# Edge keys held as eight copies in memory, each read by sixteen partitions of a broadcast

## The diff under test

`key_dram` becomes [8, 96, 128]. The one write repeats each of its 96 rows of 512 B eight times. Each broadcast of 1536 B per partition reads copy 0 for partitions 0 to 15, copy 1 for partitions 16 to 31, and so on. The 192 KB that a broadcast delivers are the same.

```diff
+COPIES = 8
...
-        key_dram = nc.dram_tensor("key_dram", [CH, P], F32, kind="Internal").ap()
+        key_dram = nc.dram_tensor("key_dram", [COPIES, CH, P], F32, kind="Internal").ap()
+
+        def keys_of(k):
+
+            rows = key_dram[:, k * CJ:(k + 1) * CJ, :].rearrange("a c e -> a (c e)")
+            return rows.unsqueeze(1).broadcast_to([COPIES, P // COPIES, CJ * P])
...
                 sp.dma_start(key_row[:, s, :],
-                             key_dram[k * CJ:k * CJ + CJ, :].rearrange("c e -> (c e)").partition_broadcast(P)
+                             keys_of(k)
                              ).then_inc(key_in[s], 16)
...
             pool.wait_ge(key_calc, 1)
-            pool.dma_start(key_dram, erow[:, 0:P]).then_inc(key_out, 16)
+            pool.dma_start(key_dram.rearrange("a k e -> k a e"),
+                           erow[:, 0:P].unsqueeze(1).broadcast_to([CH, COPIES, P])).then_inc(key_out, 16)
```

More of the change, by code:

```diff
@@ L339, in _ @@
             sp.dma_start(key_row[:, 1, :],
-                         key_dram[(FIRST - 1) * CJ:FIRST * CJ, :].rearrange("c e -> (c e)").partition_broadcast(P)
+                         keys_of(FIRST - 1)
                          ).then_inc(key_in[1], 16)
```

## The program it belongs to

```python
w = jax.nn.softplus(edge_type_weights)
mask = jnp.full((N, N), -jnp.inf, dtype=dtype)
mask = mask.at[src, dst].set(w[edge_type - 1])       # a later edge of the same pair wins
diag = jnp.diagonal(mask)
mask = mask.at[idx, idx].set(jnp.where(jnp.isneginf(diag), w[3], diag))
...
scores = jnp.einsum('hnd,hmd->hnm', q2, k2) * scale + mask[None]
```

## The kernel as it stood

| what | value |
|---|---|
| profiled execution: time, span | 499.52 us, 497.7 us |
| TensorE busy | 485.1 us (97%), 2674 matmuls |
| VectorE, ScalarE, GpSimd busy | 350.0, 242.2, 124.8 us |
| chain that ended last | TensorE 75%, DMA 12%, issue 4%, GpSimd 4% |
| `table<-evalue,where` in that chain | 9% (DMA), 4% (GpSimd) |
| 55 to 97 us | TensorE 42.00 of 42.00 us, DMA share 0.71, 182 GB/s |
| VectorE L830 waits for `U<-key_dram` | 2.5 us in all, 4 times |
| last broadcast issued, last scatter | 138.4 us, 173.4 us |

### One profiled run, no edit

One profiled execution on the slowest core, in us unless ns is written; L12 is line 12 of the kernel. 1 busy time (PEld: TensorE's weight loads), 2 busy tenths in 40 slices (PEclk: granted clock), 3 DMA queues, 4 the chain that ended last, 5 costly groups with the idle time before them and its releaser, 6 DMA issues.

```text
span 497.7 us, 7478 instructions
## 1 busy us (share of the span) xinstructions
PE 485.1 (97%) x2674; PEld 450.7 (91%) x2674; DVE 350.0 (70%) x845; ACT 242.2 (49%) x419; POOL 124.8 (25%) x143
## 2 busy tenths in 40 slices
PE   7899999999999997999999999999999999999996
PEld 5799999999998876999999999999998888888885
DVE  4988876767534319678888796968776794488294
ACT  1834333333322415586757585766756452145170
POOL 4136776778767720000000000000000000040100
PEclk9999999999999997999999999999999999999999
DMA  7687867776354462313222223224335933301363
GB/s 237 261 279 225 229 157 190 176 182 174 113 173 139 128 233 84 128 50 121 83 87 86 92 85 122 84 86 128 126 128 210 339 126 128 126 1 43 116 266 126
DMA packets 27641, 73.05 MB, mean 147 GB/s; under 512 B 6242, under 2 KB 10946, under 8 KB 27476
## 3 DMA queue, kind: packets, MB, share of 16 engines
q1 hardware_dynamic: 21396, 63.72, 40.3%
q0 software_dynamic: 4800, 7.45, 4.6%
q10 hardware_dynamic: 1408, 1.40, 0.9%
HBM read 68.52 MB, written 4.03 MB: 146 GB/s over the span
## 4 chain that ended last, share of the span: by engine, by line
PE 75%; DMA 12%; issue 4%; POOL 4%; DVE 2%; ACTq 1%; ACT 1%; POOLq 0%; DVEq 0%
PE PS L1140 28%; PE PS L1150 20%; PE PS L1145 14%; DMA table<-evalue,where 9%; POOL table L412 4%; PE PS L1251 3%; PE PS L1241 3%; PE PS L1231 3%; DMA U<-table 1%; PE PS L1379 1%; PE PS L1128 1%; DMA U<-x 1%; PE PS L1383 1%; DVE U L1116 1%; PE PS L1363 1%
## 5 line engine op out<-in xcount | busy, mean ns | idle before, releaser
L778 DVE TENSOR_TENSOR w_lo<-raw,w_hi 128x1024 fp32r<-128x1024 f32 x86 | 104.7, 1221 | 45.2 <-ACT w_hi L453 45.0
L453 ACT ACTIVATE w_hi<-raw 128x1024 fp32r<-128x1024 f32 x87 | 92.0, 1058 | 75.4 <-PE PS L1150 52.2
L412 POOL DMA_INDIRECT table<-evalue,where x96 | 105.3, 1097 | 45.1 <-issue 23.1
L1140 PE MATMUL PS<-xT_hi,w_hi 128*128 128x384 f32 x336 | 66.9, 340 | 1.4 <-issue 1.4
L1140 PE MATMUL PS<-xT_lo,w_hi 128*128 128x384 f32 x336 | 65.1, 334 | 0.0
L1145 PE MATMUL PS<-xT_hi,w_lo 128*128 128x384 f32 x336 | 65.0, 334 | 0.0
L1140 PEld LDWEIGHTS PS<-xT_hi,w_hi 128*128 128x128 f32 x336 | 58.1, 188 | 1.8 <-issue 1.8
L1140 PEld LDWEIGHTS PS<-xT_lo,w_hi 128*128 128x128 f32 x336 | 58.9, 188 | 0.3 <-DVE xT_lo L784 0.3
L1145 PEld LDWEIGHTS PS<-xT_hi,w_lo 128*128 128x128 f32 x336 | 58.8, 188 | 0.0
L424 POOL DMA_DIRECT2D Q<-rows x1 | 0.6, 557 | 166.0 <-DVE q_lo L883 166.0
L1150 PE MATMUL PS<-w_lo,T_hi 128*128 128x512 f32 x144 | 38.2, 394 | 2.3 <-DVE w_lo L778 2.3
(11 more groups left out here) (229 smaller groups left out, 799.4 us busy)
## 6 DMA issues: line engine op xcount, KB each, us to landing
raw<-weights SPq DMA_DIRECT2D x84, 512.0 KB, 3.5
U<-key_dram SPq DMA_DIRECT2D x32, 192.0 KB, 4.2
mask<-weights SPq DMA_DIRECT2D x9, 512.0 KB, 5.2
table<-Q POOLq DMA_DIRECT2D x4, 576.0 KB, 12.1
V<-conv SPq DMA_DIRECT2D x4, 512.0 KB, 5.3
U<-table POOLq DMA_DIRECT2D x3, 576.0 KB, 7.0
table<-evalue,where POOLq DMA_INDIRECT x96, 4.3
U<-x POOLq DMA_DIRECT2D x1, 1536.0 KB, 7.7
```

The lines of the kernel that those rows point to most:

```text
L412: pool.indirect_dma_start(tables[k % STREAMS], bass.IndirectOffsetOnAxis(ap=where[:, k:k + 1], axis=0), evalue[:, k:k + 1], None, bounds_c ...
L453: act.activation(w_hi[slot][:], raw[slot][:], ACT.Copy).then_inc(hi_ready[slot], 1)
L778: dve.tensor_tensor(w_lo[slot][:], raw[slot][:], w_hi[slot][:].bitcast(F32), ALU.subtract).then_inc(lo_ready[slot], 1)
L1140: pe.matmul(o, w_hi[slot][:, k * P:(k + 1) * P], src[part][:, k, :], start=(k == 0 and part == 0), stop=False)
```

## Expected

The prediction took TensorE to bound the kernel where the change acts. Lighter queues at -0.5 us and the write's delay at +0.5 us summed to no change: 499.0 us, range 496.4 to 501.8 us.

## Measured

The changed kernel takes 511.66 us, the median of 10 runs (506.66 to 514.45), the kernel before 497.48 us in 10 runs. The profiled execution of the changed kernel took 510.21 us and spans 508.4 us, 10.7 us more than the 497.7 us of before. The medians lie 14.2 us apart; the traces explain the 10.7 us of the profiled pair, and what the other runs add to it can't be seen in them.

What follows compares the result with a forecast made beforehand.

Steps and rivals of the forecast that it cites:

- Spread badly over the DMA engines: Strongest slower case: sixteen partitions per copy, landing past 6.9 us, 32 jobs each wait one or two us; about 510 us.
- the 10% that was given to slower: Whole kernel: chance 0.10 of slower by over 1%, beside 0.84 within 1% and 0.06 faster by over 1%.
- its sum: Whole kernel: -0.5 us from lighter queues and +0.5 us from the write's delay, no change.
- no fewer bytes: Broadcasts into SBUF: each still brings 192 KB and lands after 4.2 us.
- the 2.7 us between a broadcast's landing and its first use: Room before the first read at 64.76 us, so a quicker landing shortens no wait of TensorE.
- a gain of perhaps 0.5 us: Scatters before the merge: what lighter queues could do for them, worth perhaps 0.5 us.
- 3.8 us was all that a faster key path could give: TensorE's missing time in two windows: 1.5 us at the start, 2.3 us before a product held up by the merge.
- 768 packets of 46 ns and 4 us to landing: Write before the first broadcast: 768 rows instead of 96, 46 ns per packet, landing 4 us instead of 2.2.
- the room of 3 to 4 us: Fifth weight tile behind the write: room that swallows the write's delay or leaves about 0.5 us of it.

## Afterwards

### Why the prediction was wrong, and what the time went into

The main cause: the broadcasts' new source pattern has eight as its outermost level, and with it each broadcast runs on eight of the sixteen DMA engines. The traces don't name the engine of a packet, but two of their counts point to it. The hardware queue of SyncE carried 21140 packets where it had carried 21396, 8 fewer for each of 32 broadcasts; and while before up to 19 of the broadcasts' packets were under way together, with the change more than 9 were in 0.4% of the time. With four as the outermost level, 12 packets fewer per broadcast and more than 5 under way in 1.4% of the time, the kernel took 518.73 us; with sixteen outermost and the same eight copies, 503.61 us; with eight outermost but one copy, written as before, 510.76 us; with the eight-copy write and the old read, 500.66 us. So the loss follows the outermost level; the write and the copies are not needed for it. What remains with sixteen outermost, 0.7% (0.3 to 1.1%), has no cause shown.

The Trainium skill has this rule in "DMA: Bandwidth & Descriptors", "Why a DMA increments its semaphore by 16 and not by 1": the descriptor generator takes the slowest level that isn't 1 of each access pattern and uses the largest number of engines up to 16 that divides both. By that rule, the counts of 16, 8 and 4 engines agree with all six traces here. The Trainium skill says in the same section that each engine which takes part ends with one write of its own to the semaphore; the 8 and 12 small packets that are missing per broadcast agree with that. The Trainium skill also states, in "DMA: Bandwidth & Descriptors", "Rules for kernel authors", that an outermost level of c below 16 confines a DMA to at most c engines.

From there to the end of the kernel the path is this. Beside the broadcasts run the weight tiles and the scatters, the indirect writes with which GpSimd puts the edges' values into four tables. A 4096 B packet of a weight tile took 224 ns on average in place of 188 between 19.5 and 139.5 us, and 36.0% of these packets took over 160 ns in place of 9.4%. The scatters go in four dependent streams, and GpSimd can issue one every 1.28 us at best, so that a landing of more than about 5 us is waited for; from scatter 15 to scatter 60 of the 96 they took 76.1 us in place of 67.3. The 8.8 us are waits of GpSimd for landings: its pauses beyond issue grew from 4.3 to 13.1 us, and the addresses of each of these scatters had been written at least 3.5 us before. Together with a start that was 1.6 us later, the last scatter went out at 186.69 us in place of 173.42. Then follow the read of the tables, the merge into the mask, a weight tile's low part that VectorE computes behind the merge, and TensorE, whose wait there grew from 2.3 to 13.3 us. These 11.0 us are the 10.7 us by which the profiled span grew. That a scatter's landing was late because of its share on the eight fuller engines is argued from this, not shown: the traces do not say which engine carried a packet.

Point by point:

- "Spread badly over the DMA engines" was named as the strongest way to a slower end, with a time of about 510 us and a share of the 10% that was given to slower. That the broadcasts would use the DMA engines badly was right, and the size came out; the route and the chance were wrong. That the size fits is therefore luck. The prediction let it act through late broadcasts on each of 32 jobs. In fact VectorE waited 10.4 us in all for broadcasts in place of 2.5, TensorE lost nothing between 55 and 139 us, and the whole loss stood in one wait at the merge, 13.3 us in place of 2.3.
- The step that failed: in its sum the prediction took the change to leave the broadcasts' use of the DMA engines alone, with "no fewer bytes" and the same landing, so that the 2.7 us between a broadcast's landing and its first use would settle the matter. The bytes were the same; the pattern wasn't. Levels 8 x 16 x 384 against 128 x 384 were in the diff and should have been costed first.
- The second step that failed: what DMA could do to the scatters was taken as a gain of perhaps 0.5 us and never as a loss, since the last broadcast leaves long before the last scatters end. But the scatters of the middle of the stage are already close to their limit, with a median landing of 4.8 us between 30 and 150 us of the span before the change, in the 5.1 us that four issues take, and what they lose there is never given back: GpSimd worked behind the addresses by 23 us at the end before, and by 34 us with the change.
- That 3.8 us was all that a faster key path could give was a bound on the gain, and it was put beside no bound on the loss. The wait of 2.3 us at the merge said that a later end of the scatters reaches TensorE: here a last scatter 13.3 us later made that wait 11.0 us longer. It isn't one for one: with the write alone the last scatter went out 5.4 us later and the wait grew by 1.3 us.
- The write, which goes ahead of the first broadcast, was estimated at 768 packets of 46 ns and 4 us to landing. It landed in 3.8 us, and the whole software queue had 80 packets more (4880 against 4800), since the write went out as 96 packets of 4096 B where it had been 16 of 3072 B. Its price was rightly called small, and the room of 3 to 4 us for the weight tile that stands behind it held: that tile was issued 3.5 us later (27.09 against 23.62 us), and TensorE has no wait for it. The first broadcast was issued 3.0 us later (26.29 against 23.25 us), 1.4 us of which were there before the write was issued, and with the write alone the time was 500.66 against 498.56 us, a ratio of 1.0025 (0.9984 to 1.0066).
- The sum gave the separate copies themselves no effect, and nothing contradicts it: with sixteen outermost and eight copies a 1536 B packet took 139 ns, with the old read 125 to 129. The packets were shorter only where fewer engines carried them, from one copy too (113 ns).

### What to carry to other kernels

Before costing a DMA by its bytes, look at the outermost level of both sides' patterns: here 8 in place of 128 cost 2 to 3%, and putting 16 outermost with the same copies and the same bytes took most of it back. The trace tells it by the number of a queue's packets, which fell by 16 minus the level for each DMA (8 with eight outermost, 12 with four). Here a stream of dependent transfers that was within a microsecond of its limit was hurt by traffic that TensorE didn't wait for, so an engine's zero wait in the middle of a stage is no proof that its neighbours' DMAs are free. And where a row names what ended a wait for two things, the time at which the other one came should be looked up too: here rows named the addresses, which had been written more than 3 us before.

### What the runs showed of the hardware that wasn't expected

- A read with a repeated level (step 0) in the pattern counts like any other: 8 x 16 x 384 from one and the same row ran as on eight engines, though every partition got the same 1536 B.
- SyncE took 0.327 us to issue a broadcast of two levels and 0.52 to 0.60 us for three (0.521 with sixteen outermost, 0.597 with eight, 0.530 with four).
- With four outermost the broadcasts still nearly kept the pace: 32 broadcasts of 192 KB cost VectorE 28.9 us of waits, and TensorE only 1.5 us inside the first stage.
